# A graph-layer kernel: nine chunks of each pass by seven block products, their banks summed into the result's buffer, and the last chunk in banks of its own

**Profiler page.** The page is one execution under the profiler, slowest core; times in us unless marked ns, Lnnn a source line. Parts: engine busy times, 40 slices in busy tenths (PEclk is TensorE's granted clock), DMA queues, the critical chain, the costliest instruction groups (busy, mean ns, idle before and its releaser), DMA issues.

```text
span 399.6 us, 4893 instructions
## 1 busy us (share of the span) xinstructions
PE 393.8 (99%) x1840; PEld 326.6 (82%) x1840; DVE 339.0 (85%) x384; ACT 197.9 (50%) x168; POOL 50.8 (13%) x143
## 2 busy tenths in 40 slices
PE   8999999999999999999999999999999999999996
PEld 7888888888888888888888888888888888888884
DVE  3999988888776988889976999889886999889884
ACT  4554543643637655454483355455481455475520
POOL 3185413632500000000000100000000100000000
PEclk9999999999999999999999999999999999999999
DMA  7958564874626997545556697635663996525202
GB/s 256 411 204 311 215 261 159 318 261 165 231 105 235 285 410 284 198 168 206 216 195 226 147 364 278 265 105 212 221 259 151 232 372 239 210 105 215 102 0 105
DMA packets 16134, 88.91 MB, mean 222 GB/s; under 512 B 1856, under 2 KB 1856, under 8 KB 6976
## 3 DMA queue, kind: packets, MB, share of 16 engines
q1 hardware_dynamic: 15120, 80.48, 53.6%
q0 software_dynamic: 704, 7.34, 6.9%
q10 hardware_dynamic: 288, 0.79, 0.7%
HBM read 84.41 MB, written 7.34 MB: 230 GB/s over the span
## 4 chain that ended last, share of the span: by engine, by line
PE 90%; DVE 5%; DMA 3%; issue 1%; ACT 0%; SPq 0%; ACTq 0%; DVEq 0%
PE acc L597 28%; PE acc L598 28%; PE acc L601 28%; DMA raw<-xg 2%; PE acc L706 1%; PE acc L701 1%; PE acc L702 1%; DMA X<-xn 1%; PE acc L687 1%; DVE bn L441 1%; DVE aL L423 1%; DVE hL L465 1%; DVE vf L478 1%; DVE aL L435 1%; DVE xc L456 0%
## 5 line engine op out<-in xcount | busy, mean ns | idle before, releaser
L597 PE MATMUL acc<-aH,V 128*128 128x512 f32 x448 | 176.8, 395 | 0.0
L598 PE MATMUL acc<-aH,V 128*128 128x512 f32 x448 | 175.4, 391 | 0.0
L308 ACT ACTIVATE aH<-raw 128x2048 fp32r<-128x2048 f32 (+1 forms) x67 | 118.1, 1762 | 70.4 <-PE acc L601 70.0
L423 DVE TENSOR_TENSOR aL<-raw,aH 128x2048 fp32r<-128x2048 f32 (+1 forms) x67 | 139.3, 2095 | 9.5 <-ACT aH L308 9.5
L601 PE MATMUL acc<-aL,V 128*128 128x512 f32 x448 | 128.4, 391 | 0.2 <-DVE aL L423 0.2
L601 PEld LDWEIGHTS acc<-aL,V 128*128 128x128 f32 x448 | 84.0, 188 | 18.9 <-DVE aL L423 0.6
L597 PEld LDWEIGHTS acc<-aH,V 128*128 128x128 f32 x448 | 84.2, 188 | 17.6 <-issue 0.2
L598 PEld LDWEIGHTS acc<-aH,V 128*128 128x128 f32 x448 | 84.2, 188 | 17.3
L312 ACT ACTIVATE aH<-S 128x2048 fp32r<-128x2048 f32 x24 | 46.1, 1919 | 48.6 <-PE acc L601 31.0
L429 DVE TENSOR_TENSOR aL<-S,aH 128x2048 fp32r<-128x2048 f32 x24 | 54.9, 2289 | 11.9 <-ACT aH L312 11.9
L412 DVE TENSOR_TENSOR S<-raw 128x1024 f32<-128x1024 f32 x24 | 29.4, 1226 | 4.5 <-DMA raw<-adj 2.2
(11 more groups left out here) (62 smaller groups left out, 264.2 us busy)
## 6 DMA issues: line engine op xcount, KB each, us to landing
raw<-adj SPq DMA_DIRECT2D x64, 1024.0 KB, 5.0
X<-xn SPq DMA_DIRECT2D x16, 256.0 KB, 5.4
w2s<-w SPq DMA_DIRECT2D x16, 256.0 KB, 2.8
raw<-xg SPq DMA_DIRECT2D x3, 1024.0 KB, 6.3
out<-res POOLq DMA_DIRECT2D x3, 1024.0 KB, 8.4
res<-xt POOLq DMA_DIRECT2D x1, 1024.0 KB, 7.6
out<-res SPq DMA_DIRECT2D x4, 256.0 KB, 2.5
raw<-xg ACTq DMA_DIRECT2D x1, 512.0 KB, 6.8
```

Of the source, the lines that this page charges most:

```text
L308: nc.scalar.activation(high_of(g)[:, 0:blocks], raw_of(c)[:, 0:blocks], ACT.Copy).then_inc(aH_ready, 2)
L423: nc.vector.tensor_tensor(low_of(g)[:, 0:blocks], raw_of(c)[:, 0:blocks], high_of(g)[:, 0:blocks].bitcast(f32), ALU.subtract).then_inc(aL_ ...
L597: nc.tensor.matmul(acc[:, bank], weights[0], high_of(g)[:, b], start=first, stop=False)
L598: return nc.tensor.matmul(acc[:, bank], weights[1], high_of(g)[:, b], start=False, stop=False)
```

**Old kernel.**

| what | before |
|---|---|
| time, median of 3 runs | 401.31 us (401.25 to 401.57) |
| time of the profiled execution | 401.42 us |
| its span | 399.6 us |
| TensorE busy | 393.8 us (99%) |
| VectorE busy | 339.0 us (85%) |
| ScalarE busy | 197.9 us (50%) |
| GpSimd busy | 50.8 us (13%) |
| TensorE / VectorE busy in 200 to 300 us | 100.00 / 87.25 us |
| TensorE / VectorE busy in 300 to 380 us | 80.00 / 71.43 us |
| VectorE's low part of S waiting for ScalarE's high part, 113 to 385 us | 11.9 us, 13 times |
| granted TensorE clock, whole span | 0.998 |
| chain that ended last | PE 90%, DVE 5%, DMA 3% |
| extra banks folded, second boundary | banks ready 297.18 us, `E` complete 300.55 us |

**Reference program.**

```python
N, F = 4096, 256
h = jnp.maximum(layernorm(x, axis=-1), 0.0)              # (4096, 256), eps 1e-5
support = jnp.concatenate((adj @ h, adj, gx), axis=1)    # adj (4096, 4096), gx (4096, 256)
return x + support @ weight + bias                       # weight (256 + 4096 + 256, 256)
```

**Modification.**

`FAST` has nine pairs instead of eight and lies at pairs 0 to 12. ScalarE copies the high part of `S` in two halves, the first as soon as the first two sums stand. `E` is the result's own buffer `res` in passes 1 and 2, and a DMA adds it to the output before ScalarE (it was VectorE) puts the four main banks and the bias there; in the last pass a DMA adds `S` to `res`, which holds x. The last chunk doesn't go on in the four main banks: its four results go to `BA`, `BE`, `BF` and `BG`, the last 128 columns of the fourth to `C11`; VectorE adds main banks and bias to `res` ahead of that, then the five pieces. ScalarE's queue stores the last 128 columns. The low part of w3 moves from GpSimd to VectorE, and ScalarE makes the first `hH` ahead of the high part of w3.

```diff
--- before.py
+++ after.py
@@ -16,6 +16,8 @@
 WARMUP = 10
 WARM_GAP = 2
 
+MOST = 384
+
 
 A22, A11, A12, A21 = range(4)
 
@@ -25,10 +27,11 @@
 T1, T3, T2, T4 = range(4)
 
 BA, BE, BF, BG, C11, C12, C21, C22 = range(8)
-
-
-
-FAST = (1, 3, 5, 7, 8, 10, 12, 13)
+END = ((0, BA, slice(0, G)), (1, BE, slice(0, G)), (2, BF, slice(0, G)), (3, BG, slice(0, MOST)), (3, C11, slice(MOST, G)))
+
+
+
+FAST = (0, 2, 3, 5, 6, 8, 9, 11, 12)
 
 
 def pass_of(c):
@@ -94,7 +97,6 @@
         raw = sb("raw", [P, 3, 4, G])
         aH = sb("aH", [P, 3, 4, G], f32r)
         aL = sb("aL", [P, 3, 4, G], f32r)
-        res = sb("res", [P, 4, G])
         bias_s = sb("bias_s", [P, FH])
         ident = sb("ident", [P, P])
         scalars = sb("scalars", [P, 2])
@@ -126,8 +128,9 @@
         aH3 = sb("aH3", [P, 4, G], f32r)
         aL3 = sb("aL3", [P, 4, G], f32r)
         S = sb("S", [P, 4, G])
-
-        E = S
+        res = sb("res", [P, 4, G])
+
+        E = {p: res if p < PASSES - 1 else S for p in range(1, PASSES)}
 
         acc = ctx.enter_context(nc.psum_tensor("acc", [P, 8, G], f32))
         hT = [acc[:, 4 + b, :].rearrange("p (f n) -> p f n", f=FH) for b in range(2)]
@@ -155,8 +158,10 @@
 
 
         aH_ready, aL_ready, summed = sem("aH_ready"), sem("aL_ready"), sem("summed")
-        e0_ready, epart, added, complete = sem("e0_ready"), sem("epart"), sem("added"), sem("complete")
+        e0_ready, epart, complete = sem("e0_ready"), sem("epart"), sem("complete")
         out_stored, tail_stored, out_filled = sem("out_stored"), sem("tail_stored"), sem("out_filled")
+        end_stored, but_last = sem("end_stored"), sem("but_last")
+        e_stored = sem("e_stored")
 
         block = ctx.enter_context(nc.Block())
 
@@ -222,8 +227,10 @@
                 load_chunk(c)
             for j in range(4):
                 sp.wait_ge(complete, (PASSES - 1) * 4 + j + 1)
-                sp.dma_start(out[PASSES - 1, :, j], res[:, j]).then_inc(tail_stored, 16)
+                n = slice(0, MOST if j == 3 else G)
+                sp.dma_start(out[PASSES - 1, :, j, n], res[:, j, n]).then_inc(tail_stored, 16)
             sp.wait_ge(tail_stored, 16 * 4)
+            sp.wait_ge(end_stored, 16)
 
         @block.gpsimd
         def _(pool):
@@ -267,9 +274,6 @@
                 pool.wait_ge(tpart, 3 * n + 3)
                 nc.gpsimd.tensor_tensor(T4f[:, n % 3], b21, Tf[:, T2], ALU.subtract).then_inc(tf_ready, 1)
 
-            pool.wait_ge(w3H_ready, 1)
-            nc.gpsimd.tensor_tensor(V[:, :, PAIRS, 1, :], w3raw, V[:, :, PAIRS, 0, :].bitcast(f32), ALU.subtract)\
-                .then_inc(w3L_ready, 1)
             invert_root(0)
             for s in range(PAIRS):
                 if s + 1 < PAIRS:
@@ -281,6 +285,10 @@
 
             for p in range(PASSES - 1):
                 pool.wait_ge(out_filled, 16 * (p + 1))
+                if p:
+                    pool.wait_ge(epart, 4 * p)
+                    pool.dma_start(out[p], E[p][:], accum_op=ALU.add).then_inc(e_stored, 16)
+                    pool.wait_ge(e_stored, 16 * p)
                 pool.wait_ge(complete, 4 * (p + 1))
                 pool.dma_start(out[p], res[:], accum_op=ALU.add).then_inc(out_stored, 16)
                 pool.wait_ge(out_stored, 16 * (p + 1))
@@ -288,6 +296,9 @@
                     pool.dma_start(out[p + 1], xt[p + 1]).then_inc(out_filled, 16)
                 else:
                     pool.dma_start(res[:], xt[p + 1]).then_inc(res_loaded, 16)
+            pool.wait_ge(res_loaded, 16)
+            pool.wait_ge(epart, 4 * (PASSES - 1))
+            pool.dma_start(res[:], S[:], accum_op=ALU.add).then_inc(e_stored, 16)
 
         @block.scalar
         def _(act):
@@ -307,9 +318,13 @@
                 slot_free(g)
                 nc.scalar.activation(high_of(g)[:, 0:blocks], raw_of(c)[:, 0:blocks], ACT.Copy).then_inc(aH_ready, 2)
                 if fast(c):
-                    act.wait_ge(s_ready, sum(fast(d) for d in range(c)) + 1)
+
+                    n = sum(fast(d) for d in range(c))
                     slot_free(g + 1)
-                    nc.scalar.activation(high_of(g + 1)[:, :], S[:], ACT.Copy).then_inc(aH_ready, 2)
+                    act.wait_ge(spart, 2 * n + 1)
+                    nc.scalar.activation(high_of(g + 1)[:, S1:S3 + 1], S[:, S1:S3 + 1], ACT.Copy).then_inc(aH_ready, 1)
+                    act.wait_ge(s_ready, n + 1)
+                    nc.scalar.activation(high_of(g + 1)[:, S2:S4 + 1], S[:, S2:S4 + 1], ACT.Copy).then_inc(aH_ready, 1)
 
             def xg_high(half):
                 b = slice(2 * half, 2 * half + 2)
@@ -350,22 +365,31 @@
             def first_sum(p):
 
                 act.wait_ge(summed, 4 * first_group(last_fast(p) + 1))
-                nc.scalar.activation(E[:, 0], acc[:, BA], ACT.Copy).then_inc(e0_ready, 1)
-
-            def finish_first():
-
-                act.wait_ge(bias_loaded, 16)
+                if p < PASSES - 1:
+                    act.wait_ge(out_stored, 16 * p)
+                nc.scalar.activation(E[p][:, 0], acc[:, BA], ACT.Copy).then_inc(e0_ready, 1)
+
+            def finish(p):
+
+                if p == 0:
+                    act.wait_ge(bias_loaded, 16)
+
+                    act.wait_ge(vL_ready, PAIRS)
+                    act.wait_ge(tL_ready, len(FAST))
+                    act.wait_ge(t4L_ready, len(FAST))
+                else:
+                    act.wait_ge(e_stored, 16 * p)
                 for j in range(4):
-                    act.wait_ge(summed, 4 * first_group(STEPS - 1) + j + 1)
-                    nc.scalar.activation(res[:, j], acc[:, j], ACT.Identity, bias=bias_s[:, j % 2:j % 2 + 1])\
-                        .then_inc(complete, 1)
+                    act.wait_ge(summed, 4 * first_group(p * STEPS + STEPS - 1) + j + 1)
+                    nc.scalar.activation(res[:, j], acc[:, (C11 if p else 0) + j], ACT.Identity,
+                                         bias=bias_s[:, j % 2:j % 2 + 1]).then_inc(complete, 1)
 
             act.wait_ge(w1_loaded, 16)
             nc.scalar.activation(w1H[:], w1raw, ACT.Copy).then_inc(w1H_ready, 1)
             deviation(0)
+            h_high(0)
             act.wait_ge(w3_loaded, 16)
             nc.scalar.activation(V[:, :, PAIRS, 0, :], w3raw, ACT.Copy).then_inc(w3H_ready, 1)
-            h_high(0)
             xg_high(0)
             xg_high(1)
             deviation(1)
@@ -382,6 +406,8 @@
                         h_high(t + 2)
                     v_high(t + 1)
                 a_high(t + 2)
+                if t == 0 and 0 in FAST:
+                    t_high(0)
                 if t + 1 in FAST:
                     t_high(t + 1)
                 if t - 2 in FAST:
@@ -390,11 +416,13 @@
                     deviation(t + 4)
             for c in range(PAIRS + 2, CHUNKS):
                 a_high(c)
-                if c == STEPS + 1:
-                    finish_first()
+                if c % STEPS == 1:
+                    finish(pass_of(c) - 1)
                 if c % STEPS == 0 and pass_of(c) >= 2:
                     first_sum(pass_of(c) - 1)
             first_sum(PASSES - 1)
+            act.wait_ge(complete, PASSES * 4 + 1)
+            act.dma_start(out[PASSES - 1, :, 3, MOST:], res[:, 3, MOST:]).then_inc(end_stored, 16)
 
         @block.vector
         def _(dve):
@@ -407,8 +435,6 @@
                 raw_in(dve, c)
                 if n:
                     dve.wait_ge(aL_ready, 2 * first_group(max(d for d in range(c) if fast(d))) + 4)
-                if pass_of(c) >= 2:
-                    dve.wait_ge(complete, 4 * pass_of(c))
                 nc.vector.tensor_tensor(S[:, S1:S3 + 1], r[:, A21:A21 + 1].to_broadcast([P, 2, G]), r[:, A22:A11 + 1],
                                         ALU.subtract).then_inc(spart, 1)
                 dve.wait_ge(spart, 2 * n + 1)
@@ -502,33 +528,27 @@
 
                 n = 4 * (p - 1)
                 dve.wait_ge(e0_ready, p)
-                nc.vector.tensor_tensor(E[:, 1], acc[:, BF], E[:, 0], ALU.add).then_inc(epart, 1)
+                nc.vector.tensor_tensor(E[p][:, 1], acc[:, BF], E[p][:, 0], ALU.add).then_inc(epart, 1)
                 dve.wait_ge(epart, n + 1)
-                nc.vector.tensor_tensor(E[:, 2], acc[:, BG], E[:, 1], ALU.add).then_inc(epart, 1)
+                nc.vector.tensor_tensor(E[p][:, 2], acc[:, BG], E[p][:, 1], ALU.add).then_inc(epart, 1)
                 dve.wait_ge(epart, n + 2)
-                nc.vector.tensor_tensor(E[:, 3], acc[:, BE], E[:, 2], ALU.add).then_inc(epart, 1)
-                nc.vector.tensor_tensor(E[:, 1], acc[:, BE], E[:, 1], ALU.add).then_inc(epart, 1)
-                if p == PASSES - 1:
-                    dve.wait_ge(res_loaded, 16)
-                    dve.wait_ge(epart, n + 4)
-                    nc.vector.tensor_tensor(res[:], E[:], res[:], ALU.add).then_inc(added, 1)
-
-            def finish(p):
-
-                if p == 1:
-                    dve.wait_ge(bias_loaded, 16)
-                if p == PASSES - 1:
```

(58 more changed lines are left out.)

**Predicted.** TensorE was taken to bound the kernel: 401.3 - 2.0 (products) + 0.2 (stalls) - 0.6 (last addition and store) + 0.5 (short matmuls) + 0.3 (transfer of S) = 399.7 us, range 398.8 to 401.8.

**Outcome.** The kernel needs nearly the same time, 0.17% more.

| what | before | changed |
|---|---|---|
| time, median (lowest to highest) | 401.47 us (401.19 to 402.32) | 402.27 us (401.32 to 403.65) |
| ratio, with its 95% interval | | 1.0017 (1.001 to 1.0024) |
| time and span of the profiled execution | 401.42 and 399.6 us | 403.15 and 401.2 us |
| first matmul of pass 1 | 131.88 us | 132.18 us |
| from there to the last chunk's first matmul | 258.44 us | 258.08 us |

What follows compares the result with a forecast made beforehand.

Steps and rivals of the forecast that it cites:

- The saved products: Last three passes: one more seven-product chunk each, 9 products fewer at about 0.227 us, 2.0 us off the path.
- VectorE's load: Converted chunks add 13 us to VectorE, which then works about 92% of TensorE's time; 0.2 us allowed for stalls.
- the copy of the high part in two halves: Copying the sums' high part in halves should remove most of the 12 us for which the low part waited.
- the middle finishes: Leaving the two middle finishes to ScalarE gives VectorE back 6 us.
- The delay by the transfer of S: At the end, S-into-res lands 0 to 1.5 us after the last chunk's matmuls begin; 0.3 us of delay taken.
- The last store: At the end, smaller than stores landing in 2.5 us; with the shorter last addition, 0.6 us gained.
- Separate banks: Last chunk: last addition about 0.3 instead of 0.75 us; six added short matmuls cost up to 0.9, taken as 0.5.
- The strongest way to slower: VectorE's lag reaches TensorE each pass (about 1 us each), additions end 2 us after the matmuls: 402.5 us; slower 0.14.

**Why the prediction was wrong.**

The forecast was 399.7 us, faster by 1.6 us; measured were 402.27 us against 401.47, slower by 0.17%. **The main cause is the transfer that adds `S` to `res` before the last bank sums.** With that one operation given back to VectorE and all else of the change kept, the kernel took 400.86 us on a chip where the kernel before took 401.98, and the stretch from the last chunk's first matmul to the end fell from 10.90 to 9.33 us, to what it was before (9.31). That stretch took 10.9 to 11.0 us in all three traces with the transfer and 9.3 us in all four of changed kernels without it. The second cause is the transfer that adds `E` to the output in the middle passes, which held up TensorE for 0 to 1.6 us in an execution. Without both transfers the kernel took 400.31 us, beside 402.37 for the changed kernel on the same chip. The spans of the two profiled executions add up: 1.93 us saved in the passes, 1.57 us lost to the stall, 1.59 us at the end and 0.30 us at the start make the changed kernel's 1.53 us longer. Its median is only 0.80 us higher; the profiled execution (403.15 us) is one of the slower.

**The saved products: right.** Predicted were 9 products, 2.0 us. In each of the four traces of kernels with nine seven-product chunks in a pass where TensorE had no stall, the three passes up to the last chunk took 256.51 us, against 258.44 before: 1.93 us less. With the end and the finishes of the middle passes put back as before, under the new pattern of nine seven-product chunks, the kernel took 400.09 us, 1.9 us under the kernel before on the same chip.

**VectorE's load: right, and cheaper than allowed.** 0.2 us was set aside for stalls of TensorE behind a busier VectorE. None showed in the passes: a fast chunk took 4.82 us in the mean on TensorE before and after. One step in the argument missed: the copy of the high part in two halves was to remove most of the 12 us that VectorE waited for the high part of `S`. In the changed kernel the wait was still 9.1 us; it fell to 2.3 us only where ScalarE was rid of the middle finishes.

**The delay by the transfer of S: the mechanism was named, the size was wrong.** The prediction had it land 0 to 1.5 us after the last chunk's matmuls begin, and took 0.3 us for it. The traces show 1.9 us, and 1.6 us of cost. Its duration (7.0 us) was at the lower bound given, though no row before showed less than 7.6 us; it was issued late, at 385.17 us, 6.0 us after the last fast chunk where 4 had been taken: VectorE first finished the low part of the last chunk (until 381.96 us), folded the banks until 384.6, and the issue came another 0.6 us later. The arithmetic was off too. By its own figures, a landing 0 to 1.5 us into the last chunk and six to seven us of work behind it, the additions end about 1.3 us past a chunk of 5.9 us, 1 us later than the last short addition alone would; the sum took 0.3. In the trace the nine additions take 5.2 us (392.20 to 397.38), all of it after the landing, while TensorE's last chunk takes 5.9 us. With a landing 1.9 us into that chunk they end past the matmuls by 1.9 + 5.2 - 5.9 = 1.2 us, where they ended 0.4 us past them with VectorE adding `S`; the last store took 3.3 us instead of 2.5. These two times 0.8 us are the 1.6 us. Sums that could have been made while TensorE ran came after it.

**The last store: a gain that reversed.** The smaller store was to be quicker than the 2.5 us of before. It took 3.3 us, as VectorE, being behind, finished its pieces in one burst and the stores were issued within 2.2 us of each other. Where VectorE was on time, the same 64 KB store took 2.5 us, no less than a 256 KB one before. That the closeness of the stores slowed them fits all traces with an end of this form, but wasn't tried by itself.

**Separate banks: right in sum.** The last chunk's own banks were to shorten the end: the prediction gave 0.6 us for the shorter last addition and store and took 0.5 back for six more short matmuls. Without the transfers the end took 9.33 us against 9.31: nothing either way. The last addition did shrink, from 0.75 to 0.29 us.

**What the sum put at nothing: the finish that waits for a transfer.** The prediction booked the middle finishes on ScalarE as 6 us of relief for VectorE. It didn't follow what ScalarE now waits for: `E` shares the buffer `res`, so the banks can be emptied only when the transfer has landed, and the next pass starts by writing those banks. The slack was about 9.3 us: issued at 209.31, wanted by TensorE at 219.46, less 0.8 us for ScalarE to empty the first bank. In the traces, landings of 7.8 to 8.7 us cost nothing, 9.65 us cost 0.7 us, 10.4 and 10.5 us cost 1.6 us. VectorE's relief was worth nothing, since TensorE hadn't waited for it. The medians, each taken against the kernel before on its chip, give 0.4 to 0.9 us for the boundaries: the changed kernel lay 0.80 and 0.50 us above it, the kernel without that transfer 0.13 us below it; where VectorE adds `S`, the kernel lay 1.12 us below it with the transfer and 1.56 without. That the transfer also makes the spread is not shown. Eleven of twelve executions without it took 401.59 to 402.03 us, those with it 401.32 to 403.65, but the kernel before, which doesn't have it, took 401.01 to 403.28 us on the chip of the former.

The Trainium skill, page "DMA: Bandwidth & Descriptors", section "Anatomy of one DMA — SWDGE (gpsimd) path", fits a transfer issued by GpSimd as about 2.0 us plus its bytes at 436 GB/s; by that, 1 MB would be an estimated 4.4 us. The trace doesn't agree for these adding transfers: 7.0 us with no other load in flight, 7.8 to 10.5 us beside the loads of `adj`, and the measurement decides.

**The strongest way to slower, as named,** was VectorE's lag reaching TensorE in each pass and the additions ending 2 us after the matmuls, 402.5 us. Half of it happened: the additions did end late (1.2 us past the last matmul). VectorE's lag in the passes didn't. It had a chance of 0.14, too little for a transfer on the path whose landing was known only from rows of 7.6 and 8.4 us.

**The start.** The first matmul of pass 1 came at 131.88 us before and at 132.2 to 133.1 us in seven traces of kernels with the new start. So 0.3 us or more is lost there, which the sum didn't have. In the changed kernel's profiled execution TensorE waited 0.9 us in all for centred rows of x before that. Whether the low part of w3, now on VectorE, is behind it wasn't tried, and there is one trace of before.

**What stays open.** With only the end put back as before (last chunk in the main banks, `S` added by VectorE, four whole stores) the median was 401.88 us, 1.8 us above the kernel with the finishes of the middle passes put back as well, though the boundaries cost 0.4 to 0.9 us in the other comparisons; and 1.0 us above the kernel that keeps the new end and only lets VectorE add `S`, though the traces of the two ends are alike (9.27 and 9.33 us). Its twelve times lie in two groups, 399.93 to 400.99 and 401.8 to 402.92 us. The traced execution is of the first and has no stall; none of the second was traced. Stalls of 1.6 us at a boundary would fit, which isn't shown.

**What to carry to other kernels.**

- An addition moved from an engine to a transfer relieves the engine, but what waits for it now waits for a landing: follow what the transfer's semaphore releases, and put its issue time plus its longest landing beside the moment when the bottleneck engine needs the buffer or bank.
- At the end of a kernel a free engine's 2.3 us beat a transfer's 7 us. Work that doesn't need the last chunk must be done before it comes; one late operand pushes all that could have overlapped behind the last matmul.
- Relief of an engine that the bottleneck doesn't wait for is worth nothing.
- A slack of 9.3 us against landings of 7.8 to 10.5 us costs in some executions and not in others: one trace can miss the stall, or overstate it.

**What the runs showed of the hardware.**

- The 1 MB transfer that adds `E` to the output, issued at the same point of the program, landed after 8.5 to 10.5 us at the end of pass 1 and 7.8 to 8.7 us at the end of pass 2, in four traces; the adding transfer between two buffers of the core (`S` to `res`), with no other load in flight, took 7.0 us in all three traces that have it.
- Matmuls of 384 columns followed each other after about 0.17 to 0.19 us and those of 128 columns after about 0.11 us, against 0.227 us for 512: a quarter of the columns costs half the time. The six short ones and six of 384 columns together take 1.7 us where six of 512 take 1.36. The granted clock was 1.00 throughout (2.4 GHz).
